# Dividing six PSUM banks of an attention kernel four to two instead of three to three

**Trace summary.** How to read it: one execution, slowest core, us unless ns; L and a number is a source line. 1 busy time by engine, 2 the same in 40 slices (tenths; PEclk the granted TensorE clock), 3 DMA queues, 4 the chain that set the end, 5 groups by cost and what they waited for, 6 DMA issues and landing times.

```text
span 639.7 us, 25424 instructions
## 1 busy us (share of the span) xinstructions
PE 555.6 (87%) x10686; PEld 387.5 (61%) x10686; DVE 482.9 (75%) x1121; ACT 388.6 (61%) x854; POOL 162.5 (25%) x251
## 2 busy tenths in 40 slices
PE   5678789989899999989999998899999887899930
PEld 2336446666467656467776574376653587799930
DVE  6978788889999899979999989999920067545525
ACT  2224346666677767768787776677899843434414
POOL 5726006010070010250000000520000035646545
PEclk9979899999999999989999999999999998989975
DMA  6533003110121101030011000000000011322232
GB/s 164 167 106 95 28 21 117 36 56 6 53 57 42 49 4 55 3 89 4 22 37 53 6 2 4 16 23 4 3 21 2 8 33 49 91 69 60 61 127 90
DMA packets 35260, 30.92 MB, mean 48 GB/s; under 512 B 4370, under 2 KB 32988, under 8 KB 35148
## 3 DMA queue, kind: packets, MB, share of 16 engines
q1 hardware_dynamic: 30336, 22.86, 12.5%
q0 software_dynamic: 2272, 4.72, 2.3%
q10 hardware_dynamic: 2540, 1.72, 0.9%
HBM read 12.80 MB, written 6.85 MB: 31 GB/s over the span
## 4 chain that ended last, share of the span: by engine, by line
PE 50%; DVE 20%; issue 8%; ACT 7%; POOL 7%; SPq 3%; DMA 3%; POOLq 0%; DVEq 0%; ACTq 0%
PE bank L1319 14%; DVE mpart L939 13%; PE scoresT L1291 12%; PE bank L1221 10%; ACT probs L804 6%; PE scoresT L1221 5%; POOL expert_rows L692 5%; PE scoresT L1383 2%; DMA xres<-in_L_attn_x 1%; PE scoresT L1296 1%; PE bank L1256 1%; DVE stats L953 1%; SPq L441 1%; SPq L450 1%; POOL pro L674 1%
## 5 line engine op out<-in xcount | busy, mean ns | idle before, releaser
L804 ACT ACTIVATE probs<-scoresT 128x512 f32<-128x512 f32 (+3 forms) x640 | 306.3, 532 | 121.6 <-PE scoresT L1291 58.8
L939 DVE TENSOR_REDUCE mpart<-bank 128x1 f32<-128x512 f32 (+3 forms) x432 | 247.9, 603 | 26.8 <-PE bank L1226 11.9
L1291 PE MATMUL scoresT<-QA,KA 110*32 110x512 bf16 (+3 forms) x2560 | 247.8, 350 | 3.2 <-ACT probs L804 2.9
L1221 PE MATMUL bank<-KA,QA 107*32 107x512 bf16 (+3 forms) x1728 | 177.8, 357 | 18.2 <-DVE mpart L939 12.1
L1319 PE MATMUL bank<-probs,vaug 128*9 128x256 f32 (+2 forms) x2432 | 178.4, 358 | 3.4 <-ACT osb L811 1.3
L939 DVE TENSOR_REDUCE mpart<-scoresT 128x1 f32<-128x512 f32 (+1 forms) x208 | 125.6, 604 | 7.3 <-PE scoresT L1226 3.7
L1291 PEld LDWEIGHTS scoresT<-QA,KA 110*32 110x32 bf16 x2560 | 99.9, 96 | 41.3 <-ACT probs L804 7.6
L1221 PEld LDWEIGHTS bank<-KA,QA 107*32 107x32 bf16 x1728 | 64.6, 97 | 58.3 <-DVE mpart L939 35.6
L1221 PE MATMUL scoresT<-KA,QA 107*32 107x512 bf16 (+3 forms) x832 | 89.3, 353 | 5.6 <-DVE mpart L939 5.2
L1319 PEld LDWEIGHTS bank<-probs,vaug 128*9 128x9 f32 x2432 | 72.4, 90 | 34.5 <-ACT probs L804 6.4
L606 POOL CAST msplit<-negm 128x16 bf16<-128x16 f32 x16 | 3.1, 197 | 261.9 <-DVE negm L946 261.9
(11 more groups left out here) (165 smaller groups left out, 494.5 us busy)
## 6 DMA issues: line engine op xcount, KB each, us to landing
KA<-late_use SPq DMA_DIRECT2D x27, 128.0 KB
QA<-pro SPq DMA_DIRECT2D x108, 32.0 KB
pro<-in_L_ffn_w SPq DMA_DIRECT2D x16, 176.0 KB, 2.5
pro<-routed_rows SPq DMA_DIRECT2D x39, 66.0 KB
pro<-const_cos_sin SPq DMA_DIRECT2D x8, 256.0 KB
pro<-expert_rows SPq DMA_DIRECT2D x4, 512.0 KB, 5.6
QA<-pro SPq DMA_DIRECT2D x18, 64.0 KB
xres<-in_L_attn_x SPq DMA_DIRECT2D x4, 256.0 KB, 7.7
```

Of the source, the lines that this page charges most:

```text
L804: nc.scalar.activation(probs[:, t % 2, hh, q0:QT], st[:, st_bank(m), q0:QT], ACT.Exp, scale=SCALE).then_inc(exp_done, 1)
L939: V.tensor_reduce(mpart[:, n % 4, c, bb * G + hh:bb * G + hh + 1], max_bank(k)[:, 0:w], X, ALU.max).then_inc(max_read, 1)
L1221: last = M.matmul(dst[own, 0:w], QA[0:SPAN, h, bb * P + lane * STRIP:bb * P + (lane + 1) * STRIP], KA[0:SPAN, h, c * QT:c * QT + w], start ...
L1291: last = M.matmul(dst[own, q0:QT], KA[0:ROWS, h, kb * P + lane * STRIP:kb * P + (lane + 1) * STRIP], QA[0:ROWS, h, q0:QT], start=True, sto ...
```

**Starting point.**

| what | value |
|---|---|
| median of 3 runs | 642.02 us (640.79 to 646.64) |
| the profiled execution's time, span | 641.6 us, 639.7 us |
| busy: PE, DVE, ACT | 555.6 us (87%), 482.9 us (75%), 388.6 us (61%) |
| between 300 and 350 us: PE, DVE, ACT busy | 49.94, 47.64, 39.13 us of 50, clock 1.00 |
| between 480 and 500 us: PE, DVE, ACT busy | 18.94, 0.55, 19.45 us of 20, clock 1.00 |
| idle of DVE before the reductions of L939 | 26.8 us and 7.3 us, over 640 of them |

**Reference program.**

```python
q = rope(heads(x @ W_q.T + b_q)); k = rope(heads(x @ W_k.T + b_k)); v = heads(x @ W_v.T + b_v)
scores = jnp.einsum('bhtd,bhsd->bhts', q, k)
probs = jax.nn.softmax((scores + causal_mask) / jnp.sqrt(8.0), axis=-1)
out = jnp.einsum('bhts,bhsd->bhtd', probs, v)
x = _layernorm(x + out @ W_o.T + b_o)
x = _layernorm(x + top2_of_8_experts(x))      # silu(xe @ w1[e]) * (xe @ w3[e]) @ w2[e]
```

**Change tried.** The exponentials go round all four banks of `scoresT` from the first quad on. The maxima go round two banks; only the first 16 max tasks, which run ahead of the first quad, still have `acc` as a third.

```diff
-FREE_FROM = MAX_QUAD[STEPS - 1] + 2
-def st_bank(m):
-    return m % 4 if m // G >= FREE_FROM else m % 3
 def st_used(m):
-    return max([p + 1 for p in range(max(0, m - 4), m) if st_bank(p) == st_bank(m)], default=0)
+    return max(0, m - G + 1)
+def max_bank_no(k):
+    return k % 3 if k < AHEAD else k % 2
+def max_used(k):
+    return max([p + 1 for p in range(max(0, k - 3), k) if max_bank_no(p) == max_bank_no(k)], default=0)
...
         def max_bank(k):
-            b = k % 3
-            return maxbank[b] if b < 2 else acc if k < AHEAD else st[:, 3, :]
+            return (mx0, mx1, acc)[max_bank_no(k)]
...
-                        nc.scalar.activation(probs[:, t % 2, hh, q0:QT], st[:, st_bank(m), q0:QT], ACT.Exp, scale=SCALE).then_inc(exp_done, 1)
+                        nc.scalar.activation(probs[:, t % 2, hh, q0:QT], st[:, m % G, q0:QT], ACT.Exp, scale=SCALE).then_inc(exp_done, 1)
...
-                if k >= 3:
-                    pe.wait_ge(max_read, k - 2)
+                if max_used(k) > 0:
+                    pe.wait_ge(max_read, max_used(k))
...
-                h, dst = slot(g, hh), st[:, st_bank(m)]
+                h, dst = slot(g, hh), st[:, m % G]
...
-                if m == G * FREE_FROM:
-                    pe.wait_ge(max_read, TASKS)
```

**Estimate beforehand.** It took TensorE and VectorE as both nearly full where the change acts. A loss of 33 us on the maxima, less 3 us gained on the exponentials, gave 672 us, between 652 and 692 us.

**Effect.** The kernel now needs 4.7% more time.

The changed kernel takes 672.64 us as the median of 10 runs (671.35 to 676.05), against 642.34 us before (10 runs, 640.54 to 646.64): 30.3 us more, a ratio of 1.0473 with a 95% interval of 1.0446 to 1.0501. The profiled execution took 676.22 us, with a span of 674.4 us, 34.7 us more than the 639.7 us before.

What follows compares the result with a forecast made beforehand.

Steps and rivals of the forecast that it cites:

- The cause: Max tasks: two banks take the slack between two full engines; VectorE keeps full pace only if TensorE is ready at each release.
- What the exponentials gain: Score banks: TensorE waited only 2.9 us for ScalarE's reading, so a fourth bank gives back 3 us at most.
- What the maxima lose: Quads with maxima: about 0.2 us with four max tasks, 0.4 us with five; 26 to 52 us, put at 33 us.
- quads that wait already: Quads where TensorE already waits for VectorE, 12.1 us in 25 waits: they take some off the 26 to 52 us.
- The round trip of a bank: Two max banks: 0.69 us reading plus at least 0.53 us writing, 1.22 us for two reads that need 1.20 us.
- The fixed order: TensorE's order: half a weighing and a score, 0.65 us, follow every second max task, so it is not ready at each release.
- The narrow reductions: Reductions near the diagonal: being narrow, they take some off the 26 to 52 us lost; no size of their own.

**Why the prediction was right.**

The forecast was 672 us (652 to 692), slower by over 1% with a chance of 0.91; the time was 672.64 us. The cause and the direction were right. That the sum came out within 1 us was luck: its terms for a quad were too large where the scores have their full width, and larger losses in the quads with narrow scores, which it did not treat apart, made up for them.

- **The cause: confirmed.** The forecast put the loss down to the bank that the maxima lose. With that bank alone taken away, and the exponentials left on three banks, the kernel took 672.79 us, the same as the whole change (672.64 us). The kernel before took 647.14 us beside it and 642.34 us beside the whole change, so this bank alone costs 26 to 30 us.
- **What the exponentials gain: mis-sized, at 3 us.** TensorE's visible wait for ScalarE ahead of a score did fall from 2.9 us to nothing, and on the weight loads, where more of a wait shows, from 7.6 to 1.3 us. But the change with the fourth score bank is no faster than without it (672.64 against 672.79 us). TensorE waited for VectorE instead: the waits on the weight loads of the max tasks rose from 52.7 to 142.6 us.
- **What the maxima lose: the total right, its terms not.** 33 us less 3 us were forecast and 30.3 us measured. The time lies between the first and the last reduction of the maxima, which grew from 436.1 to 466.7 us: VectorE idled 22.8 us more, and its reductions overlapped less, for 7.8 us. The forecast followed a steady quad through and found a loss of 0.2 us with four max tasks and of 0.4 us with five. The starts of the scores in both traces give each quad's length, and most lost less than that: of the 42 quads of four with full-width scores half lost under 0.08 us, of the 49 of five half lost under 0.12 us. Together these 91 lost 12.3 us (0.13 and 0.14 us each on average), where the forecast's two terms give 28 us before what it took off for quads that wait already. The 42 quads on the diagonal of the running step that have max tasks, whose scores are narrower, lost 13.6 us, 0.32 us each, and the forecast gave them no term of their own; 17 quads of three max tasks among them went from 1.79 to 2.37 us. The few quads left make up the rest of the 28.6 us between the first quad's first score and the last quad's. (Two quads of the kernel before, at 67.3 and 278.8 us, were granted a clock of 0.79 and 0.77, the same quads after 1.00, and took 3.3 and 3.1 us longer than after; without them the two sums are 15.4 us over full widths and 16.9 us on the diagonal.) In one quad of four, which took 2.62 us before and 2.67 us after, the last max task waits for the second one's bank, as forecast, but it starts only 0.26 us after the score ahead of it, in place of 0.22 us; first before, then after, with its weight load:

```profile
445.07 0.39 PE L1291 MATMUL scoresT<-QA,KA 110*32 110x512 bf16 x4
...
445.29 0.39 PE L1221 MATMUL scoresT<-KA,QA 107*32 107x512 bf16 x4
```

```profile
475.46 0.39 PE L1290 MATMUL scoresT<-QA,KA 110*32 110x512 bf16 x4
...
475.72 0.10 PEld L1222 LDWEIGHTS bank<-KA,QA 107*32 107x32 bf16 x4 [0.36 <-DVE mpart L940]
475.72 0.40 PE L1222 MATMUL bank<-KA,QA 107*32 107x512 bf16 x4
```

- **The round trip of a bank: right in sum, from other parts.** The forecast took 0.69 us of reading and at least 0.53 us of writing, 1.22 us, a little more than two reductions need. The modelled length of a matmul is no latency: with VectorE idle, a reduction started 0.45 us after its matmuls had begun (216.91 to 217.36 us), and TensorE went on 0.05 us after the reading. That makes 0.45 + 0.69 + 0.05 = 1.19 us, and seven wide reductions in a row on two banks took 4.32 us, (4.32 - 0.68) / 6 = 0.61 us apart, nearly as fast as the 0.60 us on three.
- **The fixed order: a part only.** The forecast gave the loss to the weighing and score that follow each second max task. With the first four max tasks of a quad spread over it, two banks took 665.72 us and three 648.49 us; the loss fell by less than half, from 4.7% to 2.6%. That order still put a quad's fifth max task right ahead of the next quad's first, so what a wholly even order would give was not measured.
- **The narrow reductions: the wrong way.** The forecast let the diagonal take some of the loss off. VectorE's idle time before masked max tasks, those of the diagonal, grew from 11.9 + 7.8 = 19.7 us to 31.1 us, and before the unmasked ones from 8.0 + 0.6 = 8.6 us to 17.1 us. The 256 masked tasks of 640 carry more than half of the added idle time. The 56 quads with masked tasks lost 0.24 us each, the 83 with unmasked ones alone 0.19 us.

The main cause is thus shown: two engines that are both near full, TensorE (93% busy in the stretch of the maxima before the change) and VectorE (90%), lost the third bank that let one run ahead while the other was late. What makes them late is several things: the weighing between max tasks, the uneven quads of the diagonal, and VectorE's other work, such as 1.11 us of normalizing during which TensorE stood 1.02 us before a max task (seen with two banks, half reads and the other order). Reading half of each bank, which takes load off VectorE, about halved the distance between two and three banks, to 14.5 us (631.46 against 616.98 us). How the 30 us divide among these causes is not settled; the quads only show where they fall.

The Trainium skill (PSUM — Partial Sum Buffer, "PSUM bank collisions raise a hardware error") says that TensorE must not write a bank in a quadrant that VectorE is reading, and that semaphores have to keep them apart. The trace agrees as far as it goes: near 217 us of the kernel after, the third max task's matmuls began at 218.11 us, 0.06 us after the end of the reading of its bank (217.36 to 218.05 us). No run here shows a collision.

**What to carry to other kernels.**

A bank belongs to the pair of engines that have no slack between them, not to the pair in which one idles anyway: ScalarE waited 122 us for scores before the change, VectorE 34 us for maxima, and the bank went to the first. Before moving a buffer, read the waits from both sides: here the producer waited 2.9 us on the ring of the exponentials (7.6 us by its weight loads), and another buffer there gave nothing measurable, while the ring of the maxima, with its producer 93% and its consumer 90% busy, lost 30 us where the producer's visible waits had been 17.3 us. That two buffers nearly suffice for a steady round trip says little when the work around it comes in uneven pieces: half of the quads with full-width scores lost under 0.12 us each, those with narrow scores 0.32 us on average. And a sum that comes out right does not confirm its terms; the length of each quad, read from both traces, tests them one by one.

**What the hardware showed that I had not expected.**

- A reduction that follows another one starts 0.08 us before that one ends when its bank is ready (two of 0.68 us in 1.28 us). A ring that is late loses this overlap too: 7.8 us of the 30.6 us between the first and the last reduction are busy time of VectorE for the same 854 instructions.
- The wait of TensorE for VectorE reads far larger on the weight loads than on the matmuls: 142.6 us in 346 waits against 33.2 us in 80 for the max tasks of the kernel after. Neither is the time lost: from the kernel before to the kernel after the first rose by 89.9 us, the second by 15.9 us, and the stretch of the max tasks grew by 30.6 us.
